# One-core transformer layer: last stage's sums behind its third h, routing's vector work in another order, a 64-row chunk stacked to 128

## What was changed

In the last stage the second rows (batch 3) get a buffer of their own. They are loaded in the first steps of the expert loop and turned and split right behind the first h of the last stage, once the last expert product is done. The 16 sums stand behind other steps: six in the first pass (the first of them behind the third h), ten in the second (two of them behind the last eviction). Eight buffers hold the sums in place of six, and their loads and stores go in another order.

In the routing stage the comparisons that list the slots (`hot_rows`, `hot_tiles`) move from steps 4 to 9 to steps 6 to 10 and read 16-bit operands; the steps behind them and the tables for the expert loop move too, and GpSimd's split of the first expert waits for the first pass of the shared product. In the first four steps of the expert loop the turning of the last stage's first rows stands behind the step's own work.

The shared down's last chunk had 64 rows and three products. Its weights are now stored twice, one above the other, and h's low part lies above its high part, so that two products of 128 rows do it; one of them adds low by low as well.

```diff
         self.xs, self.xt = xs, xt
-        sb = Sbuf(nc, x_at)
-        self.x = sb(tag + "xT_hi", [P, DC, S], F32R), sb(tag + "xT_lo", [P, DC, S], F32R)
+        self.x = []
+        for n, at in enumerate(x_at if self.apart else (x_at,)):
+            sb = Sbuf(nc, at)
+            self.x.append([sb(f"{tag}xT{n}_{k}", [P, DC, S], F32R) for k in ("hi", "lo")])
...
             if n * IT + i >= 2:
                 pe.wait_ge(self.y_free, n * IT + i - 1)
-            pairs = [([v[self.rows(j), j, i * P:(i + 1) * P] for v in self.h],
-                      [w[self.rows(j), j, :] for w in self.down]) for j in range(SC)]
-
-            split = (lambda j: pe.wait_ge(self.h_lo, n * SC + j + 1)) if i == 0 else (lambda j: None)
-            tripled(pe, self.ps_y[:, i % 2, :], pairs, split).then_inc(self.y_ready, 1)
+            tokens, out = slice(i * P, (i + 1) * P), self.ps_y[:, i % 2, :]
+            for j in range(SC - 1):
+                if i == 0:
+                    pe.wait_ge(self.h_lo, n * SC + j + 1)
+                for a, b in TERMS:
+                    pe.matmul(out, self.h[a][:, j, tokens], self.down[b][:, j, :], start=(j == a == b == 0), stop=False)
+            if i == 0:
+                pe.wait_ge(self.h_lo, n * SC + SC)
+            both = self.h[0][:, SC - 1, tokens]
+            pe.matmul(out, both, self.down[0][:, SC - 1, :], start=False, stop=False)
+            pe.matmul(out, both, self.down[1][:, SC - 1, :], start=False, stop=True).then_inc(self.y_ready, 1)
...
-            if n == 0:
+            if n == 0 and not self.apart:
                 for i in range(IT):
                     self.high(act, 1, i)
...
-            dve.tensor_tensor(self.h[1][rows, j, :], self.hf[rows, j % 2, :], self.h[0][rows, j, :],
+            out = self.h[1][:, j, :] if j < SC - 1 else self.h[0][0:ST, j, :]
+            dve.tensor_tensor(out, self.hf[rows, j % 2, :], self.h[0][rows, j, :],
                               ALU.subtract).then_inc(self.h_lo, 1)
...
-    eng.dma_start(w[:, 0:SC - 1, :], io["d"]).then_inc(sem, 16)
-    eng.dma_start(w[HALF, SC - 1, :], io["d_rest"]).then_inc(sem, 16)
-
-
-def split_down(eng, d_hi, d_lo, d_raw, whole, sem):
-
-
-    chunks, rows = (range(SC - 1), slice(0, P)) if whole else ([SC - 1], HALF)
-    for c in chunks:
-        hi, lo, raw = (w[rows, c, :] for w in (d_hi, d_lo, d_raw))
-        last = eng.tensor_tensor(lo, raw, hi, ALU.subtract)
+    eng.dma_start(w[:], io["d"]).then_inc(sem, 16)
+
+
+def split_down(eng, d_hi, d_lo, d_raw, sem):
+
+    for c in range(SC):
+        last = eng.tensor_tensor(d_lo[:, c, :], d_raw[:, c, :], d_hi[:, c, :], ALU.subtract)
     last.then_inc(sem, 1)
...
+        pool.wait_ge(hi_in["down"], 16)
+        pool.wait_ge(raw_in["down"], 16)
+        split_down(pool, later.d_hi, later.d_lo, later.d_raw, down_ready)
         pool.wait_ge(hi_in["first"], 16)
         pool.wait_ge(raw_in["first"], 16)
+        pool.wait_ge(sh.y_ready, IT)
         split_expert(pool, later, 0, first_ready, D)
...
-            dve.tensor_tensor(row_hot[:, i, :], lane[:].unsqueeze(1).broadcast_to([P, n, P]),
+            dve.tensor_tensor(row_hot[:, i, :], lane_h[:].unsqueeze(1).broadcast_to([P, n, P]),
...
-            then(dve.tensor_tensor(hot[:], lane[:, 0:TILES_MAX].unsqueeze(1).broadcast_to([P, HN, TILES_MAX]),
+            then(dve.tensor_tensor(hot[:], lane_h[:, 0:TILES_MAX].unsqueeze(1).broadcast_to([P, HN, TILES_MAX]),
                                    tile_no[:, k * HN:(k + 1) * HN].unsqueeze(2).broadcast_to([P, HN, TILES_MAX]),
                                    ALU.is_equal))
...
+        def found_tokens():
+            then(dve.memset(later.sources[:], 0))
+            then(dve.tensor_copy(side_hot[:].rearrange("p g (a i) -> p g a i", i=SIDE), keep["ident"][:].rearrange(
+                "p (g i) -> p g i", i=SIDE).unsqueeze(2).broadcast_to([P, QUAD, P // SIDE, SIDE])))
+            then(dve.tensor_scalar(side_i[:], token_i[:, 0:1], SIDE.bit_length() - 1, None, ALU.logical_shift_right))
+            then(dve.tensor_copy(side[:], side_i[:]))
+            dve.wait_ge(listed, 1)
+            dve.tensor_copy(found[:], sh.ps_t[:, 0, 0, 0:TILES_MAX]).then_inc(found_ready, 1)
+
+        def source_rows():
+            dve.wait_ge(sources_turned, 1)
+            dve.tensor_scalar(later.sources[:, 0:TILES_MAX, :].rearrange("p t g -> p g t"),
+                              sh.ps_t[:, 1, :, 0:TILES_MAX], float(QUAD), side[:], ALU.mult, ALU.add
+                              ).then_inc(sources_ready, 1)
+
         piece = NT * TOPK // PIECES
-        work = {0: lambda: (rank(), choices()), 1: rest_of_down, 2: counts, 3: slots,
-                4: lambda: hot_rows(0, piece), 5: lambda: hot_rows(piece, piece), 6: lambda: hot_rows(2 * piece, piece),
-                7: lambda: hot_rows(3 * piece, piece), 8: lambda: hot_tiles(0), 9: lambda: hot_tiles(1),
-                11: weights, 12: schedule, 13: places, 14: slices}
+
+        work = {0: (rank, choices), 2: (counts,), 3: (slots,),
+                6: (lambda: hot_rows(0, piece),), 7: (lambda: hot_rows(piece, piece),),
+                8: (lambda: hot_rows(2 * piece, piece),), 9: (lambda: hot_rows(3 * piece, piece), lambda: hot_tiles(0)),
+                10: (lambda: hot_tiles(1),), 11: (weights,), 12: (found_tokens,), 13: (source_rows, schedule),
+                15: (places, slices), 18: (lambda: experts_first(dve),)}
...
                          ).then_inc(stage_in[v], 16)
+            if isinstance(t, int) and t == QUAD - 1:
+                for i in range(IT):
+                    sh.load(sp, 1, i)
 
         for i in range(IT):
             sh.load(sp, 0, i)
         sp.wait_ge(keep["tables_ready"], 1)
-        tiles(sp, step)
+        last = tiles(sp, step)
+        for v in range(QUAD):
+            sp.wait_ge(loaded[v], last * 64 + 128)
 
     def gpsimd(pool):
...
             high(t + 1, 1 - u)
-            if isinstance(t, int):
-                last_high(t)
             act.wait_ge(u_ready, t + 1)
             act.activation(gate[u][:], ps_u[:, u, 0, 0:FF], ACT.Silu).then_inc(gate_ready, 1)
             slice_high(t, v)
+            if isinstance(t, int):
+                last_high(t)
 
         def slice_high(t, v):
             wait(act, slice_split, t)
...
-            if isinstance(t, int):
-                sh.turn(dve, 0, t)
             if later_than(t, 0):
                 slice_low(t - 1, (v - 1) % QUAD)
                 turn_h(t - 1, 1 - u)
             low(dve, t + 1, 1 - u)
-            if isinstance(t, int):
-                sh.low(dve, 0, t)
+            if isinstance(t, int) and t:
+                sh.low(dve, 0, t - 1)
             dve.wait_ge(gate_ready, t + 1)
             dve.tensor_tensor(hf[u][:], ps_u[:, u, 1, 0:FF], gate[u][:], ALU.mult).then_inc(h_ready, 1)
+            if isinstance(t, int):
+                sh.turn(dve, 0, t)
+                if t == IT - 1:
+                    sh.low(dve, 0, t)
 
         last = tiles(dve, step)
         slice_low(last * QUAD + (QUAD - 1), QUAD - 1)
         turn_h(last * QUAD + (QUAD - 1), 1)
+
+        return lambda: dve.wait_ge(y_ready, last * QUAD + QUAD)
...
-        load(0), load(1)
-        for i in range(IT):
-            sh.load(sp, 1, i)
+        sp.wait_ge(sh.x_turned, 2 * IT)
+        for tile in order[IT:2 * IT]:
+            load(tile)
 
         for n in range(2):
             own, other = (2 + n) * IT, n * IT
-            for k in (other, other + 1, own, other + 2, own + 1, other + 3, own + 2, own + 3):
+            for k in (own, own + 1, other, own + 2, other + 1, own + 3, other + 2, other + 3):
                 store(k)
-                after = k + 2 if k < 2 * IT else k + IT
-                if after < (2 * IT if k < 2 * IT else NT):
-                    load(after)
-        for k in range(6):
-            sp.wait_ge(total_out[k], 32 if k < 4 else 64)
+                if n == 0:
+                    load(k + IT)
+        for k in range(2 * IT):
+            sp.wait_ge(total_out[k], 32)
...
-        sh.scalar(act, lambda n, j: last_take() if (n, j) == (0, 1) else None)
-
-    def vector(dve):
...
-        sh.vector(dve, sum_of, lambda n, k: combine(n * 2 * IT + k) if k < 2 * IT else None)
+        def next_rows():
+            second_free()
+            for i in range(IT):
+                sh.turn(dve, 1, i)
+                sh.low(dve, 1, i)
+
+        first = SC + IT
+        at = [2, 3, SC - 1, SC, SC + 1, SC + 2, *(first + k for k in (0, 1, 2, 3, SC - 1, SC, SC + 1, SC + 2, SC + 3, SC + 3))]
+
+        def between(n, k):
+            if (n, k) == (0, 0):
+                next_rows()
+            for c in range(NT):
+                if at[c] == n * first + k:
+                    combine(c)
+
+        sh.vector(dve, sum_of, between)
...
-            for phase in (routing, experts, combining):
-                phase[3](dve)
+            routing[3](dve)
+            combining[3](dve, experts[3](dve))
...
```

(84 more changed lines are left out.)

## What the kernel has to compute

```python
x = x + tanh(g_xattn) * attention(layernorm(x), ctx)         # keys and values: ctx, and layernorm(x) by wk, wv
n = layernorm(x)                                             # 2048 rows of 512
shared = silu(n @ W1s.T) * (n @ W3s.T) @ W2s.T               # 704 wide
probs  = softmax(n @ Wg.T)                                   # 16 experts
w, sel = top_k(probs, 4)
h      = silu(einsum('td,efd->etf', n, W1)) * einsum('td,efd->etf', n, W3)   # 352 wide
routed = einsum('etf,edf->td', h * combine.T[:, :, None], W2)                # combine: w at sel, 0 elsewhere
x = x + tanh(g_ffn) * (shared + routed)
```

## Where the time went without the edit

| what | value |
|---|---|
| median of three runs | 1215.17 us |
| time of the profiled execution | 1210.17 us |
| its span in the profile | 1208.5 us |
| TensorE busy | 1094.0 us (91%) |
| VectorE busy | 623.0 us (52%) |
| ScalarE busy | 354.1 us (29%) |
| GpSimd busy | 538.7 us (45%) |
| granted TensorE clock, mean | 0.965 |

### Profiler output for the unedited kernel

The page is one execution under the profiler, slowest core; times in us unless marked ns, Lnnn a source line. Parts: engine busy times, 40 slices in busy tenths (PEclk is TensorE's granted clock), DMA queues, the critical chain, the costliest instruction groups (busy, mean ns, idle before and its releaser), DMA issues.

```text
span 1208.5 us, 18378 instructions
## 1 busy us (share of the span) xinstructions
PE 1094.0 (91%) x5322; PEld 913.9 (76%) x5323; DVE 623.0 (52%) x1099; ACT 354.1 (29%) x649; POOL 538.7 (45%) x560
## 2 busy tenths in 40 slices
PE   3999999999999887996999889889989999996798
PEld 3888777878878665675988878778878888874476
DVE  2253363444435559763655445445555555534667
ACT  1231121122112111021544444444444444430111
POOL 4720111101200533035776656557767777627552
PEclk9999999999999988997999999989999999998699
DMA  9412440351254282223545444444544554439575
GB/s 348 174 71 85 177 157 19 120 208 69 104 208 150 119 283 58 70 96 109 162 157 162 143 137 154 145 141 157 160 146 153 148 164 155 167 114 285 177 235 161
DMA packets 67022, 182.78 MB, mean 151 GB/s; under 512 B 11376, under 2 KB 19568, under 8 KB 62960
## 3 DMA queue, kind: packets, MB, share of 16 engines
q1 hardware_dynamic: 39008, 107.66, 26.1%
q0 software_dynamic: 17616, 55.86, 14.8%
q10 hardware_dynamic: 10368, 18.88, 4.2%
HBM read 148.80 MB, written 46.14 MB: 161 GB/s over the span
## 4 chain that ended last, share of the span: by engine, by line
PE 37%; another core or an unknown queue 12%; DVE 6%; issue 4%; ACT 4%; ACTq 1%; DMA 0%; SPq 0%; DVEq 0%
PE c_ps_u L89 17%; PE c_ps_y L89 8%; PE d_ps_y L89 3%; PE d_ps_u L89 3%; PE b_ps_u L89 3%; PE c_ps_h L1529 2%; PE b_ps_y L89 1%; ACT y L1415 1%; DVE hf L1503 1%; ACT xT_hi L1409 1%; ACT gate L1434 1%; ACTq L1417 1%; ACTq L1356 1%; DVE b_h_lo L946 0%
## 5 line engine op out<-in xcount | busy, mean ns | idle before, releaser
L1322 POOL DMA_INDIRECT xs<-xn_dram,column x288 | 310.1, 1077 | 91.7 <-issue 89.6
L89 PE MATMUL c_ps_u<-expert_hi,xT_hi 128*128 x576 | 194.3, 337 | 0.0
L89 PE MATMUL c_ps_u<-expert_hi,xT_lo 128*128 x576 | 187.5, 326 | 0.0
L89 PE MATMUL c_ps_u<-expert_lo,xT_hi 128*128 x576 | 186.9, 324 | 0.0
L1488 DVE TENSOR_TENSOR expert_lo<-stage,expert_hi 128x1088 f32 x72 | 93.3, 1296 | 65.2 <-issue 33.1
L89 PEld LDWEIGHTS c_ps_u<-expert_hi,xT_hi 128*128 128x128 f32 x576 | 110.1, 191 | 0.4 <-issue 0.4
L89 PEld LDWEIGHTS c_ps_u<-expert_lo,xT_hi 128*128 128x128 f32 x576 | 110.4, 192 | 0.0
L89 PEld LDWEIGHTS c_ps_u<-expert_hi,xT_lo 128*128 128x128 f32 x576 | 109.9, 191 | 0.0
L89 PE MATMUL c_ps_y<-expert_hi,hT_hi 128*128 (+1 forms) x216 | 87.9, 407 | 21.9 <-DVE hT_lo L1482 18.2
L76 POOL TENSOR_TENSOR idle<-idle 128x1 f32<-128x1 f32 x76 | 29.0, 382 | 174.8 <-DVE column L1465 74.2
L1503 DVE TENSOR_TENSOR hf<-c_ps_u,gate 128x352 f32<-128x352 f32 x72 | 37.7, 524 | 112.5 <-ACT gate L1434 99.1
(11 more groups left out here) (265 smaller groups left out, 2468.5 us busy)
## 6 DMA issues: line engine op xcount, KB each, us to landing
stage<-we SPq DMA_DIRECT2D x76, 544.0 KB
y_dram<-y ACTq DMA_DIRECT2D x72, 256.0 KB
xs<-xn_dram,column POOLq DMA_INDIRECT x288
ctxT_hi<-ctxT POOLq DMA_DIRECT2D x4, 1024.0 KB, 7.5
ctxT_raw<-ctxT SPq DMA_DIRECT2D x4, 1024.0 KB, 4.9
ctx_raw<-ctx SPq DMA_DIRECT2D x4, 1024.0 KB, 4.9
r_t<-x SPq DMA_DIRECT2D x4, 1024.0 KB, 5.4
ctx_hi<-ctx POOLq DMA_DIRECT2D x4, 1024.0 KB, 6.9
```

The costliest lines, as they stand in the source:

```text
L89: last = pe.matmul(out, a[i], b[j], start=(n == 0), stop=(n == 3 * len(pairs) - 1))
L1322: pool.indirect_dma_start(xs[:, g, :], None, rows, bass.IndirectOffsetOnAxis(ap=sources[:, g:g + 1], axis=0)).then_inc(sem, 16)
```

## Forecast, written ahead of the run

The prediction saw the change act where VectorE decides when TensorE may go on: the shared passes beside routing (9 us gain) and the last stage (28). 1215 less 37 gave 1178 us, range 1163 to 1194.

## Measured

Run time went down by 2.1%.

The changed kernel takes 1186.96 us in the median of ten runs (1177.6 to 1199.03), the kernel before 1214.13 us on the same chip (1198.49 to 1217.69): a ratio of 0.979, 95% interval 0.974 to 0.984, 27 us less. The forecast was 1178 us, from 1163 to 1194. The ratio and its interval are of the fast runs alone, and the profiled execution of the changed kernel was a slow one (mean granted clock 0.953, in its second trace 0.976).

A forecast was written before the change was run, and what follows sets the result against it.

The forecast's parts named there:

- The last stage, 28 us forecast: Last stage: gains of 32 and 4 us less a loss of 6, sum 30, counted as 28 for late gathers.
- The other 32 us: Last stage, first pass: time beyond the matmuls' 50.0 of 82.4 us, put down to VectorE's sums between h chunks.
- the 6.82 us pause of TensorE behind the first sum: Last stage, first pass: TensorE stood 6.82 us behind VectorE, which sat 14.95 us until the first gathered parts landed.
- 2 us of waiting: Last stage, first pass: waiting left in place of 32 us, for turning four row blocks between the first two h.
- 4 forecast: Last stage, second pass: from 50 us to 46 us, a gain of 4.
- 205 and 196: Last stage: matmuls expected in the first pass (48 us) and the second (46 us) after stacking.
- The two sums behind the last eviction: End of the last stage: two sums of 3.11 us each where only a 0.75 us eviction stood, a loss of 6.
- Beside routing, 9 us forecast: Shared passes beside routing: 7 us of TensorE's waits saved, plus 2 for 8 fewer matmuls.
- The waits for h's low part (5.4 us): Beside routing: TensorE's 5.4 us wait, one of three making 13 us, of which 7 were counted as gain.
- The 4.6 us wait for an eviction: Beside routing: TensorE's 4.6 us wait, one of three making 13 us, of which 7 were counted as gain.
- the 13 us that VectorE's other order could give back: Beside routing: TensorE's waits for h's low part, an eviction and the second rows; 7 us of them counted as gain.
- the wait for the second rows (2.9 us): Beside routing: TensorE's 2.9 us wait; the longest comparison was to leave the way of the second rows.

## Review

### Why the prediction was too high in its gain, and where it was right

The change made the kernel 27 us faster, 1214.13 to 1186.96 us, ratio 0.979 (0.974 to 0.984); 37 us were forecast (1178 us). The time fell inside the range. The main cause of the gain is that VectorE's work no longer stands between the chunks of h where TensorE needs them: the last stage went from 136.1 to 125.4 us (121.1 us in a second trace), and is back at 133.1 with the sums alone put back; the shared passes beside routing went from 127.5 to 115.3 us, where the kernels with routing's new order have 112 to 115 us and those with the old one 123 to 128, and none of its moves was run apart. The main cause of what is missing is that GpSimd's indirect gathers hold TensorE's signals up: with plain loads in their place the changed kernel's last stage takes 105.4 us.

**The last stage, 28 us forecast, 11 and 15 us in two traces. This step failed:** "The other 32 us come from sums that VectorE takes between the h chunks". They were mostly not the sums' doing. With the gathers replaced by plain loads of as many bytes, and the sums where they had always been, the kernel before needs 116.0 us for the stage in place of 136.1, and 61.2 for its first pass in place of 82.4: some 20 of the 32 us are the gathers', and 11 are left for the sums and the loads they wait for; the new order, with plain loads in both, is worth 10.6 us (116.0 to 105.4). The trace of before had the sign already, ScalarE idle for 29.3 us before two silus, with something remote as what ended it:

```profile
1115.09 0.60 ACT L931 ACTIVATE d_silu<-d_ps_u 128x512 f32<-128x512 f32 x1 [16.18 <-remote]
...
1129.33 0.60 ACT L931 ACTIVATE d_silu<-d_ps_u 128x512 f32<-128x512 f32 x1 [13.13 <-remote]
```

The last matmuls of these two chunks end at 1106.41 and 1111.99 us, 8.7 and 17.3 us earlier. The forecast read the 6.82 us pause of TensorE behind the first sum, which is VectorE's, and gave the rest of the first pass to it. The changed kernel shortens the hold and keeps most of it: the same silu starts 14.7 us (11.8 in the second trace) behind the modelled end of the matmul that releases it, TensorE then runs at 1.2 GHz, and the first pass takes 64.4 us (62.5 in the second trace) where 50 were forecast. With plain loads the changed kernel does the first pass in 49.2 us (1058.5 to 1107.7) and the stage in 105.4. So the time for the matmuls was right within 1 us, and what stood beside it, 2 us of waiting, was too little by 12 to 14. Against the kernel before the first pass gained 18 and 20 us (32 forecast), the second 0 and 4.5 (4 forecast), and the end lost 7.4 and 9.6 (6 forecast).

The Trainium skill, page "Perfetto Trace Analysis", section "Tensor Engine Instruction (MATMUL, LD_WEIGHTS)", says that the end of a matmul in the profile is estimated from its size, and that the signal is given only once PSUM has acknowledged the write. The trace agrees as far as it goes: the recorded ends (1108.60 and 1114.19 us) are 4.0 and 14.7 us ahead of the silus that the signals released, and nothing in TensorE's own rows says so. In the traces with plain loads the same distance is 0.04 us, so it is not the estimate of the end that makes it.

**The places of the sums.** That they matter was right: with the 16 sums back in their old places, and all else of the change kept, the last stage takes 133.1 us in place of 121 to 125. For the rows turned and loaded ahead, the buffers and the stacking together 3 us are left.

**The second pass and the stacked chunk.** Stacking takes four matmuls from each pass. The forecast took off the eight of both passes twice, and so had 205 and 196 where the traces have 209 and 200; at 0.235 us each that is 0.9 us a pass. The second pass was forecast at 46 us; undisturbed it took 45.5 us for its 200 matmuls, which is 0.228 us each. In the first trace a pause of TensorE (2.8 us) and the lower clock behind it made 50 us of it.

**The two sums behind the last eviction.** A loss of 6 us was forecast. The chain of the changed kernel ends so:

```profile
1199.29 0.75 DVE total L989
1200.04 0.67 DVE total L1676
...
1205.35 0.75 DVE total L1676
```

From the end of the eviction (1200.04) to that of the last sum (1206.10) it is 6.1 us, as forecast. What was not counted is that the eviction itself now comes behind another sum: it starts 1.6 us behind TensorE's last matmul (1197.66), 3.8 in the second trace, where it was 0.1 us before. From the last matmul to the end of the span it is 3.5 us before and 10.9 after (13.1 in the second trace).

**Beside routing, 9 us forecast, 12.2 measured.** All of it lies in the first of the two passes. By TensorE's timeline the second one begins at 499.03 us before and at 485.67 us after; to the expert loop it is 60.7 us before and 61.9 after. The waits for h's low part (5.4 us) are gone, as forecast. Two readings were off. The 4.6 us wait for an eviction was put among the 13 us that VectorE's other order could give back. It lies at the end of the second pass, where VectorE itself stood still for TensorE's signal while GpSimd gathered the first rows (529.7 to 549.8 us), as its timeline of before shows:

```profile
542.60 0.75 DVE L973 SCALAR_TENSOR_TENSOR acc<-b_ps_y,gates,acc 128x512 f32<-128x512 f32 x1 [4.13 <-remote]
552.56 1.41 DVE L973 SCALAR_TENSOR_TENSOR acc<-b_ps_y,gates,acc 128x512 f32<-128x512 f32 x2 [9.21 <-remote]
```

The last matmuls of the two tiles end at 539.64 and 544.20 us, so 3.0 and 8.4 us of this are late signals. The changed kernel has them too, 3.3 and 5.8 us. And the wait for the second rows (2.9 us) did not go, it is 3.4 us. What came instead is the clock: in the kernel before it stood at 0.59 and 0.73 between 470 and 490 us, behind the waits for h's low part, in the changed one at 1.00 and 0.83. Yet a kernel with routing's new order and the stacking alone took 1190.17 us against 1198.08 (ratio 0.998, 0.994 to 1.002), and the changed kernel with its sums back in their old places has 0.999 (0.9925 to 1.0047), though by their traces both are 15 us shorter than before beside routing. So it stays open how much of these 12 us reaches the end.

**16-bit operands bring nothing.** The comparisons' rows, before and after (shortest, median, longest ns):

```profile
L1173 DVE TENSOR_TENSOR slot_hot<-lane,row_no x4: 2248/2281/2282, 473.0 to 487.9; 128x2048 f16<-128x2048 f32 x4
...
L1180 DVE TENSOR_TENSOR tile_hot<-lane,tile_no x2: 3879/3880/3880, 492.4 to 499.6; 128x3584 f16<-128x3584 f32 x2
```

```profile
L1189 DVE TENSOR_TENSOR slot_hot<-lane_half,row_no x4: 2277/2279/2700, 473.2 to 486.2; 128x2048 f16<-128x2048 f16 x4
...
L1196 DVE TENSOR_TENSOR tile_hot<-lane_half,tile_no x2: 3876/4429/4982, 488.8 to 501.9; 128x3584 f16<-128x3584 f16 x2
```

The longest `tile_hot` comparison has even grown by 1.1 us, from 3.88 to 4.98 us, and the eight short ones behind it from 2.06 us to 7.54. GpSimd's split of the first expert, put behind the first pass by the change, now runs beside them (482.5 to 500.8 us) and takes 18.3 us in place of 11.7. The Trainium skill, page "SBUF — State Buffer", section "SBUF: two separate sides", says that VectorE and GpSimd share one pair of ports under an exclusive lock, which a VectorE instruction with two SBUF inputs takes against a GpSimd instruction that reads SBUF, and that the one that comes second waits for the other's whole instruction. The trace agrees in that both engines are slower when they meet: the comparison is at 3.88 us with the split in its old place, at 4.98 with it beside, and its twin behind the split's end (501.9 us) is at 3.88 again. No run here tried the split in a third place.

### What to carry to other kernels

Before a pause is put down to the engine that was waited for, compare the start of the waiting instruction with the end of the one that should have released it; a gap of microseconds, marked as remote, means here that the signal was late, and moving VectorE's work did not close it: 17.3 us before, 14.7 and 11.8 after. Where it falls together with indirect gathers of GpSimd, replace them once by plain loads of the same bytes and read the stage again: here that was worth 16 to 20 us of that stage, more than the 11 to 15 us of its reordering. And price a stage by stages of several traces, since one execution's expert loop was 31 us longer than that of another execution of the same kernel (535.7 and 504.2 us).

### What was not expected of the hardware

TensorE's signals come late while GpSimd issues indirect gathers: 11 to 18 us before the fifth silu of the last stage in all six traces with gathers, and 0.04 us in the two with plain loads of the same 16 MB. Whether it is the gather's addressing or GpSimd's work for it, and by what way it reaches TensorE's signals, stays open. Beside routing two evictions of the kernel before started 3.0 and 8.4 us behind the matmuls that they waited for, while GpSimd gathered. In the hold of the changed kernel TensorE itself slowed from 19 matmuls in 4 us to 3, with 4.8 us of pauses that no wait in the profile explains, and went on when the gathers had landed; in the second trace one such pause is 8.4 us. The expert loop gathers as well and shows such waits of ScalarE (3.29 us before an eviction at 1060.15 us of the kernel before, marked as remote); what they cost there was not tried. 16-bit inputs left a broadcast comparison of 2048 elements at 2.28 us, and one of 3584 at 3.88.
